# Unread products in TensorE's waits of a chunked delta recurrence

**Profile.** How to read it: one execution, slowest core, us unless ns; L and a number is a source line. 1 busy time by engine, 2 the same in 40 slices (tenths; PEclk the granted TensorE clock), 3 DMA queues, 4 the chain that set the end, 5 groups by cost and what they waited for, 6 DMA issues and landing times. The chain is left out here.

```text
span 874.7 us, 13770 instructions; the slowest of 8 cores (859.7 to 874.7 us)
## 1 busy us (share of the span) xinstructions
PE 724.4 (83%) x4326; PEld 440.2 (50%) x4326; DVE 526.8 (60%) x2127; ACT 363.6 (42%) x950; POOL 120.3 (14%) x248
## 2 busy tenths in 40 slices
PE   1499699999984899992888998988638999986996
PEld 0244335666672555671554564545315556653564
DVE  4868236544534377755967859999635667603643
ACT  2245436544524466632344333534224356644221
POOL 0010004333322043423300000000112000000000
PEclk9999688888886879995758858999868689986999
DMA  4440197200002700000432213231022400000000
GB/s 120 59 102 0 33 152 174 78 1 1 1 1 58 191 4 2 1 1 7 114 75 57 64 24 88 61 99 32 7 80 79 137 1 2 2 1 0 1 1 13
DMA packets 45432, 42.12 MB, mean 48 GB/s; under 512 B 15360, under 2 KB 36256, under 8 KB 45232
## 3 DMA queue, kind: packets, MB, share of 16 engines
q1 hardware_dynamic: 45360, 41.24, 19.7%
HBM read 39.45 MB, written 7.01 MB: 53 GB/s over the span
## 5 line engine op out<-in xcount | busy, mean ns | idle before, releaser
L895 POOL TENSOR_SCALAR a_probs<-a_probs,a_rinv 128x512 f32<-128x512 f32 (+3 forms) x128 | 76.6, 612 | 165.6 <-DVE a_rinv L1081 165.6
L1654 DVE TENSOR_TENSOR_SCAN d_results<-l_terms,l_bounds 128x81 f32<-128x81 f32 (+9 forms) x256 | 81.7, 319 | 1.3
L1666 DVE TENSOR_TENSOR l_terms<-d_gram,d_results 128x6 f32<-128x6 f32 (+9 forms) x525 | 75.9, 198 | 0.0
L937 PE MATMUL ps<-a_KT,a_QT 64*128 64x512 f32 (+3 forms) x256 | 74.1, 639 | 2.2 <-DVE a_V L1045 0.9
L1068 DVE TENSOR_REDUCE a_top<-ps 128x1 f32<-128x512 f32 x64 | 41.4, 686 | 54.4 <-PE ps L937 54.4
L948 PEld LDWEIGHTS ps<-ident,a_probs 128*128 128x128 f32 x416 | 49.5, 151 | 48.8 <-POOL a_probs L895 43.1
L948 PE MATMUL ps<-ident,a_probs 128*128 128x128 f32 x416 | 66.5, 304 | 5.3 <-ACT a_PT L1021 3.7
L1008 ACT ACTIVATE a_probs<-ps,a_top 128x512 f32<-128x512 f32 x64 | 43.4, 682 | 59.0 <-DVE a_top L1068 59.0
L961 PE MATMUL ps<-a_PT,a_V 128*64 128x128 f32 x832 | 66.4, 304 | 0.0
L2881 ACT ACTIVATE a_PT<-ps 128x512 f32<-128x512 f32 (+1 forms) x96 | 45.4, 527 | 34.9 <-PE ps L2725 22.7
L961 PEld LDWEIGHTS ps<-a_PT,a_V 128*64 128x64 f32 x832 | 49.5, 149 | 12.4 <-issue 12.2
(11 more groups left out here) (450 smaller groups left out, 1440.7 us busy)
## 6 DMA issues: line engine op xcount, KB each, us to landing
d_gram<-grams SPq DMA_DIRECT2D x28, 336.0 KB, 3.7
copies<-table SPq DMA_DIRECT2D x1, 5120.0 KB, 35.8
bias<-copies SPq DMA_DIRECT2D x4, 1024.0 KB, 13.9
l_w<-in_L_ffn_W_dram SPq DMA_DIRECT2D x16, 256.0 KB, 5.8
bias<-in_all_latents_dram SPq DMA_DIRECT2D x8, 256.0 KB, 4.9
l_keys<-key_rows SPq DMA_DIRECT2D x8, 256.0 KB, 5.9
l_wg<-in_L_ffn_wg_dram SPq DMA_DIRECT2D x8, 192.0 KB, 5.1
l_wu<-in_L_ffn_wu_dram SPq DMA_DIRECT2D x8, 192.0 KB, 5.2
```

Source lines behind the costliest of these rows:

```text
L895: nc.gpsimd.tensor_scalar(probs[:, n % PROBS, 0:width], probs[:, n % PROBS, 0:width], rinv[:, n:n + 1], 1.0, ALU.mult, ALU.mult).then_inc( ...
L937: nc.tensor.matmul(c.ps[n % S_BANKS][:, 0:a.keys(m) * P], queries, keys, start=True, stop=True).then_inc(scored, 1)
L1654: return nc.vector.tensor_tensor_scan(line(results, p % (2 * PAIR)), line(terms, term_at(p)), line(bounds, bound_at(p)), 0.0, ALU.subtract ...
L1666: return nc.vector.tensor_tensor(to, coefs, both(p).unsqueeze(2).unsqueeze(3).broadcast_to([P, 2, n, 3]), ALU.mult)
```

**Timings so far.**

- median of 3 runs: 878.97 us (873.42 to 883.86)
- profiled execution, its own time: 876.62 us
- span of the slowest core (core 4): 874.7 us
- spans of the eight cores: 859.7 to 874.7 us
- mean granted clock of TensorE, core 4: 0.838
- busy share of the span: TensorE, VectorE, ScalarE: 83%, 60%, 42%
- scans of the recurrence (L1654), first and last start: 424.5 and 614.8 us

**Computes.**

```python
def step(state, qkv):
    q_t, k_t, v_t = qkv
    v_old = jnp.einsum('bhd,bhde->bhe', k_t, state)
    delta = jnp.clip(v_t - v_old, -CLAMP, CLAMP)
    update = jnp.clip(BETA * k_t[..., :, None] * delta[..., None, :], -CLAMP, CLAMP)
    state = state + update
    m = jnp.max(jnp.abs(state), axis=(-2, -1), keepdims=True)
    state = jnp.where(m > STATE_CAP, state * 0.9, state)
    o = jnp.clip(jnp.einsum('bhij,bhj->bhi', state, q_t), -CLAMP, CLAMP)
    return (state, o)
final_state, outs = jax.lax.scan(step, state0, (qT, kT, vT))
```

```python
h = jax.nn.gelu(jnp.einsum('td,edf->etf', x, W1) + b1[:, None, :])
eo = jnp.einsum('etf,efd->etd', h, W2) + b2[:, None, :]
out = jnp.einsum('te,etd->td', w, eo)
```

**Modification.** A new function writes products of a bf16 identity with itself, repeated over 384 columns, into columns 128 to 511 of the base bank. Nobody reads them. Each is added to what the bank holds there (`alone=False`: neither start nor stop). Chunks 1 to 8 get two of them after the base's start, ahead of the gathering product. Chunks 1 to 8 get three, and the later ones two, after the gathering product and half of an expert's down products, ahead of the wait for the mask.

```diff
+def unread_products(nc, c, bank, n, columns=4 * P, alone=True):
+
+    for _ in range(n):
+        nc.tensor.matmul(bank[:, 512 - columns:512].rearrange("p (b k) -> p b k", k=P), c.ident16[:],
+                         over_blocks(c.ident16[:], columns // P), start=alone, stop=alone)
...
                         nc.tensor.matmul(c.ps[base_bank][:, 0:3 * n], c.ident[:],
                                          k.start3[:, targets, :].rearrange("p n c -> p (n c)"), start=True, stop=False)
+                    if 1 <= m <= 8:
+                        unread_products(nc, c, c.ps[base_bank], 2, 3 * P, False)
                     for n in split_down(m):
                         down(n, (0,))
...
                     for n in split_down(m):
                         down(n, (1,))
+                    if m >= 1:
+                        unread_products(nc, c, c.ps[base_bank], 3 if m <= 8 else 2, 3 * P, False)
                     if m >= 1:
                         first, n = base_targets(m)
                         pe.wait_ge(masked, m)
```

**Forecast.** VectorE bounds the recurrence at the full clock, TensorE at the low one. Gains of 10.3 us and some of 8.1 us, less about 2 us, were taken as 11 us for the slowest core: 868 us, range 857 to 883 us.

**Effect.** The kernel now needs 0.82% less time.

The kernel with the unread products takes 872.3 us (median of 18 runs) where the one before takes 879.4 us (18 runs). The ratio is 0.9918, 95% interval 0.9887 to 0.995: faster by 0.8%, or about 7.2 us. Some executions are of a slower kind, in which the cores of one die have a lower granted clock, and a ratio and its interval are taken from the others alone.

A forecast was written before the change was run, and what follows sets the result against it.

The forecast's parts named there:

- What bounds the recurrence: Delta recurrence: VectorE bounds it at the full clock (busy 85.1 of 88 us), TensorE at or near 1.2 GHz.
- Free at the full clock: Wait for the masked state, full clock: three unread products (0.85 us) fit into TensorE's 1.00 us of idle time.
- Dear at the low clock: Chunks 1 to 8 at the low clock: five products add up to 2.1 us per chunk's path, estimated at half.
- The second low stretch goes: Recurrence, 498 to 527 us: if the clock no longer stays low there, the slowest core gains 10.3 us.
- Some of the first stretch comes with it: Recurrence, 435 to 463 us: some of 8.1 us lost may be regained, less about 2 us for low-clock products.
- the size of the sum: Whole kernel: both low stretches' gains less the products' cost, reduced for the slowest of eight cores, taken as 11 us.
- The way to a slower kernel: Clock stays low for eight or so chunks, each 1.1 us longer: 888 us; chance of over 1% slower 0.14.

**Why the prediction was right in its sign and too high in its size.**

The prediction said 868 us, 11 us less than the 878.97 us measured for the kernel before; the change gives 872.3 us against 879.4 us, a ratio of 0.9918 (0.9887 to 0.995). The time lies in the stated range of 857 to 883 us, and the gain is two thirds of the one forecast.

In what follows the recurrence is the time from VectorE's first scan start to its last, its later part is that from 60 us behind the first scan on, and the low clock is the 1.2 GHz level of TensorE; all are means of the eight cores of one profiled execution where nothing else is said.

The main cause: the unread products of chunks 9 to 31 keep TensorE at 2.4 GHz in the later part of the recurrence. There the time at the low clock fell from 23.5 to 4.6 us, with it VectorE's idle time from 9.3 to 2.9 us, and the recurrence from 184.3 to 176.7 us. With the products in chunks 9 to 31 alone it took 177.9 us, with those in chunks 1 to 8 alone 183.6 us. Most of the gain is one stretch: from the tenth to the twelfth chunk six of eight cores had a low clock before and none has now, and on core 0 the same two chunks take 10.42 us in place of 16.32 us, with the same 9.5 us of VectorE work.

- **What bounds the recurrence.** It was said that VectorE does at the full clock and TensorE at the low one. Right: the kernel with products only in the later chunks does the same 115 us of VectorE work, on core 0, in 116.60 us at a clock of 1.00, where the kernel before needed 123.80 us at 0.90. At the low clock it is TensorE's queue that counts: five products more in it make a chunk longer by 1.0 us.
- **Free at the full clock.** It was said that the products fit into TensorE's wait for the masked state. Right: after, the product that reads the state gathered by TensorE and masked by VectorE starts 0.05 us behind the mask, and a chunk that had the full clock in both kernels takes as long with five unread products as with none (4.9 us from the fifth mask to the sixth). The price of one was somewhat low: 0.28 and 0.48 us had been worked out from a product of 512 columns, and one of 384 took 0.33 us at the median and 0.53 us at most.
- **Dear at the low clock.** It was estimated that five products put 1.1 us on the path of a low-clock chunk, half of a bound from rows of a wider product. In the trace it is about 1.0 us: from the second mask to the third, at the low clock throughout, it is 5.95 us without them, 6.27 us with three in the wait for the mask and 6.91 us with all five.
- **The second low stretch goes.** Right on the core that it was read from: 0.53 became 1.00 in the same 29 us of core 4, and VectorE's work there rose from 18.69 to 27.83 us.
- **Some of the first stretch comes with it.** It was said that some of its 8.1 us may come, less about 2 us. Hardly: between 9 and 60 us behind the first scan the low clock fell from 33.0 to 26.1 us, but VectorE's idle time only from 15.2 to 14.3 us. A drop at the seventh chunk is gone on all eight cores (7.2 us became 5.5 us), while each of the first chunks that stays at the low clock pays its 1.0 us: on core 2 this part had 16.5 us of idle time. The products of chunks 1 to 8 together are worth some 1 us (recurrence 176.7 us with them, 177.9 us without), which is within the spread of the cores.
- **The step that failed is the size of the sum.** It took the 10.3 us that VectorE lost in one stretch of the slowest core as the gain, and let everything else cancel. But that core had a 27.3 us long low stretch there, while five others had one of 13.7 us and two none: its recurrence took 190.3 us, theirs 181.1 to 186.5 us. The stretch had lengthened its chunks by 10.3 us on the one, by 5.9 us on each of the five and by nothing on the two, which is 5.0 us in the mean. Over eight cores the idle time of the later part fell by 9.3 - 2.9 = 6.4 us and that of the first part by 0.9 us, together 7.3 of the 7.6 us that the recurrence lost. The prediction did say that the slowest of eight gains less than the sum, but gave the 11 us without a working; the mean of the cores, which the trace before shows, comes nearer.
- **The way to a slower kernel** was that the clock stays low for eight chunks with 1.1 us more on each path. It occurred in part, on cores whose first low stretch was long (clock 0.65 over 51 us on core 2), but for four chunks and not eight, and was outweighed by the 6.4 us behind.

That it is the work given to TensorE and not the place or number of the instructions is shown by size alone, on one chip: with a single product of 24 columns in each of the 86 places the time was that of the kernel before (ratio 1.0008, 0.9993 to 1.0024) and 20.0 us of low clock were left in the later part; with a product of 384 columns in only 23 of them the ratio was 0.9902 (0.9862 to 0.9942), with 5.9 us left. Each product comes with one weight load, so 86 loads did less than 23, and the loads are not what carries the gain. Whether the columns count or the time that TensorE is at work (0.17 and 0.33 us a product) isn't settled, as both changed together. Three products of 24 columns in each place left 16.5 us, but on another chip and with cores from 7.1 to 24.6 us, so that this says little.

The traces agree with the Trainium skill, "TensorE: Matmul & The Clock Gate", section "What's actually happening", in that the low level is the default and activity lifts it: products put into TensorE's waits in chunks 9 to 31 alone took the later part on core 0 from 0.90 to 1.00. They don't agree if "busy" in its table of the two states is read as the profile's busy time: on core 4 of the kernel before, TensorE was busy 29.00 of 29 us and its clock stayed at 0.53. The measurement decides: busy time by the profile doesn't tell that the clock will rise.

What stays open, first: with the products of chunks 1 to 8 alone the ratio was 0.9944 (0.9891 to 0.9997), more than the 0.7 us that its recurrence lost, and what they bring to the whole kernel isn't known better than that. Second: from the last scan to the end the kernel took 259.0 us before and 255.4 us after, on code that the change doesn't touch. This isn't tied to the products: with all of them but those ahead of the gathering product the later part of the recurrence had only 3.8 us of low clock, yet the rest took 258.2 us, and one core of the kernel before had 254.4 us. It goes with low-clock stretches in later layers (61 to 66 us of them in the cores at 254 us, 77 to 78 us in nearly all of those at 257 to 261 us), and where those fall was not tried.

**What to carry to other kernels.**

Where an engine's time depends on TensorE's clock, look for waits in which TensorE stands idle anyway at the full clock, and read whether the stage is bound by another engine there; a wide product that nobody reads then costs nothing (0.05 us between mask and next product here) and can keep the clock. Put it where the clock is still high: here 23 such products brought nearly all that 86 did, and five in a chunk that was already at the low clock cost about 1.0 us; the early ones brought about 1 us in all, which is within the spread of the cores. Size such a gain by the mean over the cores and not by the core that happened to be slowest.

**What the runs showed of the hardware that was not expected.**

- One product of 384 columns in each of 23 chunks nearly suffices: low clock in the later part 5.9 us, against 3.0 us with two in each and 23.5 us with none (20.0 us on its own chip with 86 products of 24 columns).
- A longer low stretch isn't ended by a queue that is full by the profile: busy 29.00 of 29 us at a clock of 0.53. A product takes longer at the low clock, so the busy time rises when the clock falls. With TensorE 45.80 of 51 us busy (core 4, products in the early chunks alone) the clock was 0.67; with 40.39 of 51 us and none of them, 0.70.
- The clock fell again and again in the recurrence of the kernel before, though TensorE stood idle for no longer than 2.0 us at a time on any core.
- One of the drops that are left follows a longer wait: in the kernel with one product in each of chunks 9 to 31, VectorE once waited 1.80 us for a DMA on core 4, TensorE stood idle 2.37 us for VectorE, and 1.6 us later the clock was at 0.50 for 6.7 us.
- Cores that run the same code differ in where the clock falls: the recurrence took 181.1 to 190.3 us on the eight cores of one execution of the kernel before, and 173.5 to 180.1 us after.
